# Two tiles at least for every expert, units of weights beside 14 tiles, late weights behind six tiles' transposes

## What was changed

Every expert now has two tiles at least, so the list has up to 46 tiles; an expert with 129 tokens or more has as many tiles as before. The second 128 rows of each region are filled with padding rows in the second token step. Units 11 to 15 are split between the stages, and 16 to 47 beside 14 tiles instead of seven. POOL splits none. The late weights come in six loads of two units each, one behind the transposes of each of the first six expert tiles, instead of three loads, two of them in the token stage. In SP's step the first transpose is now ahead of the load of the tile after next.

```diff
-NT = (K * T + K * (P - 1) + (E - K) * P) // P
+MIN = 2
+NT = K * T // P + (E - K) * MIN + K * (MIN - 1)
...
-LATE = 0, NTOK * D, NTOK * D + T // 2 + 12 * D, (E - EARLY) * WEXP
+LATE = (E - EARLY) * UNITS // 2
 SHIFT = 2
 SPLIT_A = 11
-SPLIT_B = 20
-BESIDE = E - 1
+SPLIT_B = 16
+BESIDE = MIN * (E - 1)
...
             def token_step(t):
                 load_tile(t)
+                if t.is_first():
+                    sp.dma_start(pad_rows[:], a["pad_rows"]).then_inc(s_pad, 16)
+                if t.is_first(2) and not t.is_first():
+                    sp.wait_ge(s_pad, 16)
+                    for e in range(E):
+                        row = e * REGION + P
+                        sp.dma_start(routed[row:row + P, :], pad_rows[:]).then_inc(s_second, 16)
+                    sp.dma_start(routed[E * REGION:E * REGION + P, :], pad_rows[:]).then_inc(s_spare, 16)
+                    sp.dma_start(out[T:T + P, :], pad_rows[:, 0:D]).then_inc(s_out0, 16)
...
-            sp.wait_ge(xn_done, NTOK)
-            sp.wait_ge(s_out0, 16 * NTOK)
-            load_late(0)
...
-            sp.wait_ge(out_mm, NTOK)
-            load_late(1)
             pad_regions(sp, 0, 2)
...
                 load_xs(Tile(0, n))
-            load_late(2)
             pad_regions(sp, 4, 6)
...
             def expert_step(t):
+                turn_h(t, 0)
                 if not (isinstance(t.pair, int) and t.at() >= NT - 2):
                     load_xs(t.plus(2))
-                turn_h(t, 0)
                 turn_h(t, 1)
+                if t.is_first(LATE):
+                    if t.is_first():
+                        sp.wait_ge(xn_done, NTOK)
+                        sp.wait_ge(s_out0, 16 * (NTOK + 1))
+                        sp.wait_ge(out_mm, NTOK)
+                    load_late(t.at())
...
             def scatter(i):
+                if i.is_first():
+                    pool.wait_ge(s_second, 16 * E)
...
-            def expert_step(t):
-                rest_of_units(units_beside(t.plus(1)))
-                add_tile(t)
...
-            for u in units_left[SHIFT:-4]:
+            for u in units_left[SHIFT:SHIFT + 1]:
                 round_unit(u)
             affine_xs(Tile(0, 0))
             round_xs(Tile(0, 0))
-            for u in units_left[-4:]:
+            for u in units_left[SHIFT + 1:]:
                 round_unit(u)
-            pipeline(act, expert_step, 0, LEAST, BESIDE + 1, 0)
+            pipeline(act, expert_step, 0, LEAST, BESIDE + 2, 0)
...
-                plan(nc.vector.tensor_scalar(cnt_i[:], cnt[:], float(P - 1), float(P), ALU.add, ALU.max))
+                plan(nc.vector.tensor_scalar(cnt_i[:], cnt[:], float(P - 1), float(MIN * P), ALU.add, ALU.max))
```

More of the change, by code:

```diff
@@ L290, in adaln_moe @@
         s_early = [sem(f"s_early{p}") for p in range(2)]
-        s_late = [sem(f"s_late{n}") for n in range(len(LATE) - 1)]
+        s_late = [sem(f"s_late{n}") for n in range(LATE)]
         split_hi = sem("split_hi")
         split_lo = sem("split_lo")
-        split_lo_p = sem("split_lo_p")
         experts_ready = sem("experts_ready")
@@ L331, in adaln_moe @@
         s_spare = sem("s_spare")
+        s_second = sem("s_second")
         s_tail = [sem(f"s_tail{e}") for e in range(E)]
@@ L373, in units_beside @@
             first, last = (SPLIT_B + -(-(E * UNITS - SPLIT_B) * n // BESIDE) for n in (t.at(), t.at() + 1))
-            assert last >= min(E, t.at() + 2) * UNITS
+            assert last >= min(E, (t.at() + 1) // MIN + 1) * UNITS
             return [Unit(u) for u in range(first, last)]
-        def of_pool(u):
-            return u.known and u.at() >= SPLIT_B and u.at() % 3 == 2
         def wait_unit(engine, u):
[L384 to L388, removed]
+            engine.wait_ge(split_lo, u.at(1, 1))
         NCONST = 5
@@ L463, in load_late @@
             def load_late(n):
-                c0, c1 = (EARLY * WEXP + c for c in LATE[n:n + 2])
+                c0, c1 = (EARLY * WEXP + 2 * u * I for u in (n, n + 1))
                 sp.dma_start(w_all[:, c0 + SHIFT * I:c1 + SHIFT * I], a["w_exp"][:, c0:c1]).then_inc(s_late[n], 16)
@@ L469, in _ @@
                 fill_out(Tile(n // 2, n % 2))
-            sp.dma_start(pad_rows[:], a["pad_rows"]).then_inc(s_pad, 16)
-            sp.wait_ge(xn_done, NTOK)
-            sp.wait_ge(s_out0, 16 * NTOK)
-            load_late(0)
-            sp.wait_ge(s_pad, 16)
-            sp.dma_start(out[T:T + P, :], pad_rows[:, 0:D]).then_inc(s_out0, 16)
-            sp.dma_start(routed[E * REGION:E * REGION + P, :], pad_rows[:]).then_inc(s_spare, 16)
-            sp.wait_ge(out_mm, NTOK)
-            load_late(1)
             pad_regions(sp, 0, 2)
@@ L514, in expert_step @@
             def expert_step(t):
+                turn_h(t, 0)
                 if not (isinstance(t.pair, int) and t.at() >= NT - 2):
                     load_xs(t.plus(2))
-                turn_h(t, 0)
                 turn_h(t, 1)
-            pipeline(sp, expert_step, 0, LEAST, 2, 0)
+                if t.is_first(LATE):
[4 more added lines that the diff above has]
+                    load_late(t.at())
+            pipeline(sp, expert_step, 0, LEAST, LATE, 0)
             n = tile_count(sp)
@@ L608, in add_tile @@
                     yo[:, t.parity, :], None, compute_op=ALU.add).then_inc(s_add, 16)
[L610 to L615, removed]
-            def expert_step(t):
-                rest_of_units(units_beside(t.plus(1)))
-                add_tile(t)
             pool.wait_ge(s_out0, 16 * (NTOK + 1))
-            rest_of_units(units_beside(Tile(0, 0)))
-            pipeline(pool, expert_step, 0, LEAST, BESIDE + 1, 0)
+            pipeline(pool, add_tile, 0, LEAST, 2, 0)
             pool.wait_ge(plan_step, PLAN)
@@ L713, in round_unit @@
                 if u.known and u.at() >= EARLY * UNITS:
[L714 to L717, removed]
+                    act.wait_ge(s_late[u.at() // 2 - EARLY * UNITS // 2], 16)
                 elif u.known and u.at() >= SPLIT_A:
@@ L1055, in rest_of_unit @@
             def rest_of_unit(u):
-                if of_pool(u):
-                    return
                 dve.wait_ge(split_hi, u.at(1, 1))
@@ L1139, in _ @@
             dve.sem_inc(experts_ready, 1)
-            for u in units_left[:-4]:
+            for u in units_left[:SHIFT + 1]:
                 rest_of_unit(u)
@@ L1199, in expert_step @@
                     if u.at() % UNITS == UNITS - 1:
-                        wait_unit(dve, u.plus(-1))
                         wait_unit(dve, u)
@@ L1206, in _ @@
             rest_of_xs(Tile(0, 0))
-            for u in units_left[-4:]:
+            for u in units_left[SHIFT + 1:]:
                 rest_of_unit(u)
             ready = SPLIT_B // UNITS
-            for u in range(ready * UNITS - 2, ready * UNITS):
-                wait_unit(dve, Unit(u))
+            wait_unit(dve, Unit(ready * UNITS - 1))
             dve.sem_inc(experts_ready, ready - 1)
-            pipeline(dve, expert_step, 0, LEAST, BESIDE + 1, 0)
+            pipeline(dve, expert_step, 0, LEAST, BESIDE + 2, 0)
             n = tile_count(dve)
```

## What the kernel has to compute

```python
E, K, H, I = (8, 2, 256, 896)
logits = jnp.einsum('th,eh->te', x, w_gate)
probs = jax.nn.softmax(logits, axis=-1)
topw, topi = jax.lax.top_k(probs, K)
topw = topw / jnp.sum(topw, axis=-1, keepdims=True)
comb = jnp.sum(jax.nn.one_hot(topi, E, dtype=x.dtype) * topw[..., None], axis=1)
g = jnp.einsum('th,eih->eti', x, w1)
u = jnp.einsum('th,eih->eti', x, w3)
h = jax.nn.silu(g) * u
out = jnp.einsum('eti,ehi->eth', h, w2)
y = jnp.einsum('te,eth->th', comb, out)
...
x = x + ffn(cond(x, ...))
```

## The kernel as it stood

| what | value |
|---|---|
| median of 3 runs | 471.83 us (470.83 to 473.33) |
| the profiled execution's own time | 475.75 us |
| span in the profile | 473.9 us |
| PE busy | 393.0 us (83%) |
| DVE busy | 275.0 us (58%) |
| ACT busy | 240.2 us (51%) |
| POOL busy | 172.9 us (36%) |
| last token tile's ranking matmuls on PE | 167.7 us |
| first expert tile's input turned on PE | 179.4 us |

### Profiler output for the unedited kernel

How to read it: one execution, slowest core, us unless ns; L and a number is a source line. 1 busy time by engine, 2 the same in 40 slices (tenths; PEclk the granted TensorE clock), 3 DMA queues, 4 the chain that set the end, 5 groups by cost and what they waited for, 6 DMA issues and landing times.

```text
span 473.9 us, 10753 instructions
## 1 busy us (share of the span) xinstructions
PE 393.0 (83%) x2531; PEld 272.2 (57%) x2532; DVE 275.0 (58%) x898; ACT 240.2 (51%) x494; POOL 172.9 (36%) x176
## 2 busy tenths in 40 slices
PE   4547988999999306887888999999999999999962
PEld 2235777887787202554545666666676666666641
DVE  1547778778876387786874454454454454453520
ACT  2622657667765347766863444444444444343520
POOL 3352367777755421345542112212212212212121
PEclk9768899999999656899999999999999999999986
DMA  7962568789778824345436556556556556557581
GB/s 238 335 229 45 173 217 262 234 284 281 238 249 278 301 100 156 70 83 72 72 63 120 90 97 120 99 85 121 99 86 119 102 90 112 106 85 111 90 99 16
DMA packets 93971, 69.03 MB, mean 146 GB/s; under 512 B 71032, under 2 KB 88457, under 8 KB 93563
## 3 DMA queue, kind: packets, MB, share of 16 engines
q1 hardware_dynamic: 85338, 55.07, 46.2%
q0 software_dynamic: 8032, 13.15, 14.3%
q10 hardware_dynamic: 576, 0.53, 0.3%
HBM read 39.86 MB, written 12.36 MB: 110 GB/s over the span
## 4 chain that ended last, share of the span: by engine, by line
PE 52%; issue 13%; POOL 10%; DVE 9%; DMA 9%; ACT 4%; SPq 2%; POOLq 1%; DVEq 0%; ACTq 0%
PE bank L1378 15%; PE bank L1379 15%; PE bank L1380 15%; POOL routed_rows L572 3%; DMA both<-both 3%; DMA routed_rows<-both,slot 3%; POOL both L541 2%; DMA both<-routed_rows 2%; PE bank L1387 2%; POOL r_y L546 1%; ACT w_all L732 1%; POOL pw_idx L538 1%; DVE both L1146 1%; PE bank L1236 1%; ACT both L768 1%
## 5 line engine op out<-in xcount | busy, mean ns | idle before, releaser
L1378 PE MATMUL bank<-w_all,both 128*128 x576 | 175.3, 311 | 18.4 <-DVE both L1146 7.3
L1379 PE MATMUL bank<-w_all,both 128*128 x576 | 176.8, 310 | 0.0
L1380 PE MATMUL bank<-w_all,both 128*128 x576 | 174.9, 310 | 0.0
L606 POOL DMA_INDIRECT out_rows<-both,tok x36 | 57.7, 1602 | 187.0 <-DVE both L1175 177.5
L1378 PEld LDWEIGHTS bank<-w_all,both 128*128 128x128 f16 x576 | 56.8, 99 | 50.2 <-issue 25.8
L759 ACT CAST both<-both 128x512 f16<-128x512 f32 x72 | 40.7, 565 | 82.1 <-DVE both L1154 64.1
L1159 DVE TENSOR_TENSOR both<-both 128x512 bf16<-128x512 f32 x72 | 49.1, 681 | 49.9 <-ACT both L759 49.9
L1154 DVE TENSOR_TENSOR both<-both,bank 128x512 f32<-128x512 f32 x72 | 44.3, 615 | 55.2 <-PE bank L1380 54.4
L1380 PEld LDWEIGHTS bank<-w_all,both 128*128 128x128 bf16 x576 | 57.1, 99 | 27.1 <-issue 1.5
L1379 PEld LDWEIGHTS bank<-w_all,both 128*128 128x128 f16 x576 | 56.8, 99 | 26.5 <-issue 1.0
L752 ACT ACTIVATE both<-bank 128x512 f32<-128x512 f32 x72 | 38.9, 540 | 45.8 <-PE bank L1380 45.8
(11 more groups left out here) (150 smaller groups left out, 495.8 us busy)
## 6 DMA issues: line engine op xcount, KB each, us to landing
w_all<-in_w_exp SPq DMA_DIRECT2D x16, 1008.0 KB, 5.5
both<-routed_rows SPq DMA_DIRECT2D x38, 129.0 KB, 2.1
w_all<-in_w_exp SPq DMA_DIRECT2D x2, 2048.0 KB, 10.8
both<-in_x_t SPq DMA_DIRECT2D x16, 128.0 KB, 2.3
out_rows<-w_all SPq DMA_DIRECT2D x16, 128.0 KB, 5.1
w_all<-in_x SPq DMA_DIRECT2D x2, 768.0 KB, 12.7
w_all<-in_w_exp SPq DMA_DIRECT2D x1, 1280.0 KB, 6.0
both<-both SPq DMA_TRANSPOSE x72, 3.2
```

The costliest lines, as they stand in the source:

```text
L606: nc.gpsimd.indirect_dma_start(out, bass.IndirectOffsetOnAxis(ap=tok[t.parity][:, 0:1], axis=0), yo[:, t.parity, :], None, compute_op=ALU. ...
L1378: mm(o, x_hi, w(w_hi, 0), start=first, stop=False)
L1379: mm(o, x_hi, w(w_lo, 1), start=False, stop=False)
L1380: return mm(o, x_lo, w(w_hi, 0), start=False, stop=last)
```

## Measured

Slower: a run takes 8.8% more time than it did.

The kernel with the change takes 514.48 us (median of 4 runs, 513.79 to 515.23), the kernel before 472.40 us beside it: a ratio of 1.088, 95% interval 1.084 to 1.093. The change makes it slower by 42 us.

What follows compares the result with a forecast made beforehand. The prediction took the expert stage as bound by TensorE wherever other engines keep up. It summed 471.8 - 7 (token stage) - 8 (units) + 1.5 (late loads) = 458, plus 2 for small experts: 460 us, range 450 to 470.

Steps and rivals of the forecast that it cites:

- The token stage: End of the token stage: taking the late loads out saves VectorE's two scatter waits less a small rest, about 7 us.
- The units: Expert stage, 203 to 251 us: splitting 32 units beside 14 tiles wins back 8 of 12 us lost on TensorE.
- The late loads behind the transposes: Expert stage: six late loads standing in the queue ahead of transposes lose 1 or 2 us again.
- Small experts: Expert stage: 2 us added for the chance that some expert has at most 128 tokens, whose second tile costs 7.1 us.
- the strongest way to the other side: Two or more small experts (14 us or more) and transposes of six tiles delayed: gain cancels or about 475 us.

Runs made afterwards that it cites:

- run 36: Not a label of a run: words of "both kernels run 36 tiles", the count of expert tiles before and after the change.

## Looking back

### Why the prediction was wrong

**The main cause was left out.** The prediction forecast 460 us and gave the reordering in SyncE's step (the first transpose of a tile ahead of the load of the tile after next) no term at all, and no reason for that. With this order alone undone the kernel takes 477.1 us instead of 514.5, and with this order alone put into the kernel before it takes 516.3 instead of 470.8. SyncE works its program in order. The load of the tile after next, which before was issued as soon as PE had turned (transposed) the input in its buffer and VectorE had taken the old tile's numbers, now stands behind a transpose that may only start when PE has finished half a down product. That product stands on PE behind the turn of the next tile's input, so load, turn, product and transpose form one loop: 3.9 us from a turn to the transpose's issue (the turn, a gate product and half a down product on PE), 1.24 us to issue the transpose, 1.5 us to read the row number and issue the load, 2.2 us until it lands and PE turns the input, 8.8 us together. PE's own work in a tile is 7.1 us, and the loop is longer. The loss is 1.7 us in each tile that PE bounds, up to the last. Of the 37 us, a second buffer, which takes the wait for the last tile's product away, gives back 25; reading the row number ahead gives back 21; both give back 33. They overlap, since each only shortens the loop until the next limit.

Even without the order the forecast fails: 477.1 us is above its 450 to 470, and the steps behind its sum come out as follows.

**The token stage: 7 us, from two waits of VectorE for scatters.** The mechanism was right, the term too large. After the change the two waits, 4.40 and 3.38 us, are gone, and VectorE numbers the last tile's rows at 160.07 instead of 166.09. But it then waits 1.72 us for PE's gate products of that tile, where before it had no such wait, so the last scatter is issued at 168.33 instead of 172.59 and the first expert tile's input is turned only 4 us earlier. The step that failed was to take both waits whole, as if nothing else were nearly as late. Part of the 4 us is chance between executions. With the old token stage or the late loads put back into it, three executions turned the first input at 174.6, 176.9 and 179.4; five with the late loads out of it did so at 172.0 to 175.4. The means are 3 us apart.

**The units: 8 of the 12 us back.** A unit is 128 x 896 weights that are split while expert tiles run. The forecast is half right. With order and late loads undone, the stretch from 203 to 251 us has 301 matmuls instead of 254, which are 6.7 of its 12 us, and the first nine tile periods sum to 70.6 us instead of 78.9. But the units now stand beside 14 tiles, and the next six periods sum to 47.0 instead of 42.6: 4 us are given back where before there was no loss. The units' new places are worth 4 us in these periods and 0.7% (0.3 to 1.0) in the time. The estimate looked only at the stretch that gets lighter. No run separates the spreading from taking POOL off the splitting.

**The late loads behind the transposes: 1 or 2 us.** Too small, and by another mechanism. Loading the last two experts' weights in six loads behind tiles costs about 9 us (477.1 against 467.8), what it gives in the token stage already taken off. It is not the transposes that suffer: PE waited 0.4 us for them in these tiles. The add of a tile's output, an indirect DMA that POOL issues, lands in 6.3 to 8.4 us in these tiles instead of 3.7 to 4.3; VectorE may not write the next token numbers before, waited 10.9 us for it, and releases the next load of rows only after, for which PE waited 7.1 us instead of 1.5. Behind two of these waits, of 2.02 and 1.94 us, PE was granted 0.50 of its clock (1.2 GHz), and the mean over the 48 us from 203 was 0.93 instead of 1.00; an estimate from this is 3 us lost. The first nine periods are 81.3 us instead of 70.6.

**Small experts: 2 us, for the chance of one.** It did not come: both kernels run 36 tiles. The early padding writes did not hold up the scatters either: of POOL's waits before them none was for these writes.

Put together: about 3 us less for the units and 9 more for the late loads make 478 from 472.4; with the order undone 477.1 was measured. This is the bookkeeping of the same runs and no further test. The order's 37 us on top are the measured 514.5. The warning named as the strongest way to the other side, small experts and delayed transposes, was the wrong one: the loop was in the diff, visible as a transpose's wait ahead of a load in one engine's program.

### What to carry to other kernels

When an instruction that waits is moved ahead of a prefetch on the same engine, its wait, its issue time and whatever is computed behind it become part of the prefetch: follow the wait back, and if it leads to work behind the consumer of that prefetch, add up the loop and compare it with a tile's bound. A register read for a later transfer belongs ahead of the wait, where it is hidden. Large loads moved into a stage that seems to have DMA time to spare must be set against every small transfer there that gates an engine, and work spread over more tiles can cost in the tiles that it is spread to.

### What the runs showed of the hardware

Issuing a transpose holds SyncE's queue for 1.24 us, a plain load of 129 KB for 0.36 us; reading one row number into a register and what goes with it cost 1.1 us between two issues (1.53 us between the transpose's issue and the load's with the read between them, 0.43 with it moved ahead).

Six loads of 896 KB, issued by SyncE behind tiles, made adds issued by POOL land in 6.3 to 8.4 us instead of 3.7 to 4.3 (in the changed kernel, with the same loads and the transposes in another place, 4.1 to 6.9), though the two are on different queues. The Trainium skill, "DMA: Bandwidth & Descriptors", section "Issuing engines are not separate DMA queues", says that DMAs of all issuing engines run on the same 16 DMA engines and interleave; this case's landing times agree: the DMA engines were 66% busy between 203 and 251 us with the loads behind tiles, and 51% with them put back. The same page, section "Queues, rings and completion order", says that a semaphore increment lands only after every earlier write of that DMA engine, across its queues. That would make a small transfer wait for a large one's writes; the runs here show the late landing, but not whether it comes from this or from shared bandwidth.
